# Projecting the next tile before the current one is normalized and stored

**Trace summary.** The page is one execution under the profiler, slowest core; times in us unless marked ns, Lnnn a source line. Parts: engine busy times, 40 slices in busy tenths (PEclk is TensorE's granted clock), DMA queues, the critical chain, the costliest instruction groups (busy, mean ns, idle before and its releaser), DMA issues.

```text
span 5701.7 us, 50497 instructions; the slowest of 8 cores (5678.0 to 5701.7 us)
## 1 busy us (share of the span) xinstructions
PE 4381.8 (77%) x19240; PEld 2068.1 (36%) x19240; DVE 1565.0 (27%) x2225; ACT 824.5 (14%) x1085; POOL 295.7 (5%) x64
## 2 busy tenths in 40 slices
PE   5565456887999865879998658799985597999764
PEld 2222222845444322354443214444432144444321
DVE  4444444123221212232212121322131313221213
ACT  2222222001110022011100210111011202110011
POOL 2232222000000000000000000000000000000000
PEclk8787778988999877889998778899987798999877
DMA  4444454321334311213352112233421121335310
GB/s 153 187 184 162 177 199 162 104 74 52 96 104 89 67 59 37 74 52 102 98 101 54 59 37 74 69 94 104 89 52 59 37 89 45 89 104 99 71 30 22
DMA packets 687391, 515.01 MB, mean 90 GB/s; under 512 B 272889, under 2 KB 653873, under 8 KB 673330
## 3 DMA queue, kind: packets, MB, share of 16 engines
q1 hardware_dynamic: 674482, 427.89, 27.1%
q10 hardware_dynamic: 10368, 75.50, 3.2%
q0 software_dynamic: 2304, 8.39, 0.4%
HBM read 427.85 MB, written 83.89 MB: 90 GB/s over the span
## 4 chain that ended last, share of the span: by engine, by line
PE 65%; DVE 10%; ACT 8%; DMA 6%; POOL 5%; issue 4%; DVEq 0%; ACTq 0%; SPq 0%; POOLq 0%
PE ps L182 65%; POOL wb L206 5%; ACT wb L201 2%; ACT sp L201 2%; DVE Hb L196 2%; DVE A L196 2%; DVE tb L196 2%; ACT Hb L201 1%; DVE on_ L196 1%; DMA wa<-wu 1%; DMA wa<-wg 1%; DMA wa<-wd 1%; DVE rq L196 1%; DVE ta L196 1%; ACT x L201 1%
## 5 line engine op out<-in xcount | busy, mean ns | idle before, releaser
L182 PE MATMUL ps<-hhb,wa 128*128 128x512 bf16 x3840 | 868.5, 384 | 11.3 <-DVE A L196 11.3
L182 PE MATMUL ps<-hhb 128*128 128x512 bf16 x2304 | 550.5, 405 | 422.4 <-DVE hhb L196 361.4
L182 PE MATMUL ps<-hhb,wb 128*128 128x512 bf16 x3840 | 851.0, 379 | 0.0
L182 PE MATMUL ps<-Hb,wb 128*128 128x512 bf16 x768 | 343.1, 617 | 337.6 <-DVE Hb L196 337.6
L182 PE MATMUL ps<-A,wa 128*128 128x512 bf16 (+2 forms) x2240 | 558.6, 412 | 53.3 <-DVE A L196 39.8
L182 PEld LDWEIGHTS ps<-hhb,wa 128*128 128x128 bf16 x3840 | 379.4, 99 | 476.9 <-issue 35.7
L182 PEld LDWEIGHTS ps<-hhb,wb 128*128 128x128 bf16 x3840 | 375.8, 98 | 453.0
L182 PEld LDWEIGHTS ps<-hhb 128*128 128x128 bf16 x2304 | 235.6, 103 | 738.4 <-issue 500.4
L182 PE MATMUL ps<-A,wb 128*128 128x512 bf16 (+1 forms) x1984 | 425.8, 376 | 2.6 <-DVE A L196 2.6
L182 PEld LDWEIGHTS ps<-A,wa 128*128 128x128 bf16 (+1 forms) x2240 | 248.8, 114 | 360.1 <-issue 145.4
L196 DVE TENSOR_TENSOR A<-A,ps 128x512 f32<-128x512 f32 x384 | 264.0, 688 | 217.3 <-PE ps L182 210.5
(11 more groups left out here) (121 smaller groups left out, 2876.0 us busy)
## 6 DMA issues: line engine op xcount, KB each, us to landing
stage<-xin SPq DMA_DIRECT2D x64, 512.0 KB, 12.8
wa<-h_wg SPq DMA_DIRECT2D x64, 512.0 KB, 4.2
wa<-l_wg SPq DMA_DIRECT2D x64, 512.0 KB, 5.4
wb<-h_wu SPq DMA_DIRECT2D x64, 512.0 KB, 4.3
wb<-l_wu SPq DMA_DIRECT2D x64, 512.0 KB, 5.5
wa<-wg SPq DMA_DIRECT2D x8, 2048.0 KB, 10.7
wa<-wu SPq DMA_DIRECT2D x8, 2048.0 KB, 10.6
wa<-wd SPq DMA_DIRECT2D x8, 2048.0 KB, 10.6
```

The lines of the kernel that those rows point to most:

```text
L182: last = ee.matmul(o, l, r, start=s, stop=p)
```

**Starting point.**

- time, median of 2 runs: 5698.53 us (5697.29 to 5699.77)
- profiled execution, its time: 5703.6 us
- its span on the slowest core (core 1): 5701.7 us
- TensorE matmul (PE) busy: 4381.8 us, 77%
- VectorE (DVE) busy: 1565.0 us, 27%
- ScalarE (ACT) busy: 824.5 us, 14%
- mean granted TensorE clock, core 1: 0.864
- chain that ended last: PE 65%, DVE 10%, ACT 8%, DMA 6%, POOL 5%

**Computes.**

```python
h = rmsnorm(x, attn_norm_w)
x = x + linear_attention(h, Wq, Wk, Wv, Wo, out_norm_w)   # chunks of 128, state S += k^T v
h = rmsnorm(x, mlp_norm_w)
x = x + silu(h @ Wgate) * (h @ Wup) @ Wdown
...
x = layernorm(x + attn_layer(x))
x = layernorm(x + (gelu((x @ U1) @ V1 + b1) @ U2) @ V2 + b2)
```

**Change tried.** The Q, K and V projections become a function `emit_qkv`, called once ahead of the loop and then at the end of each tile but the last: behind the statistics of the layer norm of `x1` and the mean squares of the next `x0`, and ahead of the normalizing (`apply_ln`) and the store. The mean squares go to a tile of their own, `rrep2`. The normalizing writes into `x1` instead of `A2`, and the store transposes from there. The weight halves of the projections go to `wb` first and then `wa`, where they went to `wa` first.

```diff
-        def stats_rms(src, srcres, rowbank, bcbank):
+        def stats_rms(src, srcres, rowbank, bcbank, dst="rrep"):
...
-            s_act(rowb, rowa, AF.Exp, scale=sb["cNH"][0:1, 0:1],
-                  reads=["mrep", "cNH"], writes=["rrep"])
+            rowd = ap(sb[dst], 0, [[512, 1], [1, 512]])
+            s_act(rowd, rowa, AF.Exp, scale=sb["cNH"][0:1, 0:1],
+                  reads=["mrep", "cNH"], writes=[dst])
...
+        def emit_qkv():
             for (nm, dst_off, dst_res, kind) in [
...
-                    buf = "wa" if (cb % 2 == 0) else "wb"
+                    buf = "wb" if (cb % 2 == 0) else "wa"
...
+        def emit_store(tl):
+            for c in range(CPT):
+                for kcg in range(2):
+                    bank = (c * 2 + kcg) % 4
...
+                    trs(items, reads=X1K + ["ident"], writes=[f"ps{bank}"])
+                    v_op("tensor_copy",
+                         aap(12288 + c * 1024 + kcg * 512, [[16384, 128], [1, 512]]),
+                         ps[bank][:, :], writes=["A3", f"ps{bank}"])
+                dma("G", ap(y_t, (tl * TT + c * 128) * D, [[D, 128], [1, D]]),
+                    aap(12288 + c * 1024, [[16384, 128], [1, 1024]]),
+                    reads=["A3"])
+
+        emit_loads(0)
+        emit_intr_xg(0)
+        stats_rms(sb["x0"], X0K, 4, 5, "rrep2")
+        emit_qkv()
+
+        for tl in range(NT):
...
             stats_ln(sb["x1"], X1K)
+            if tl + 1 < NT:
+                stats_rms(sb["x0"], X0K, 4, 5, "rrep2")
+                emit_qkv()
             apply_ln(sb["x1"], X1K,
-                     lambda kc: aap(8192 + kc * TT, [[16384, 128], [1, TT]]),
-                     ["A2"])
-
-            if tl + 1 < NT:
-                stats_rms(sb["x0"], X0K, 4, 5)
-
-            for c in range(CPT):
...
+                     lambda kc: sb["x1"][:, kc * TT:(kc + 1) * TT],
+                     X1K)
+            emit_store(tl)
```

More of the change, by code:

```diff
@@ L137, in build_nc @@
             ("rrep", [128, 512], F32), ("mrep", [128, 512], F32),
+            ("rrep2", [128, 512], F32),
             ("onesc", [128, 1], F32), ("onesr", [1, 128], F32),
@@ L301, in stats_rms @@
                   reads=["ceps", "cD"], writes=["mrep", f"ps{rowbank}"])
-            s_act(rowb, rowa, AF.Exp, scale=sb["cNH"][0:1, 0:1],
-                  reads=["mrep", "cNH"], writes=["rrep"])
-            mm([(ps[bcbank][:, :], sb["onesr"][:, :], rowb, True, True)],
-               reads=["onesr", "rrep"], writes=[f"ps{bcbank}"])
+            rowd = ap(sb[dst], 0, [[512, 1], [1, 512]])
+            s_act(rowd, rowa, AF.Exp, scale=sb["cNH"][0:1, 0:1],
+                  reads=["mrep", "cNH"], writes=[dst])
+            mm([(ps[bcbank][:, :], sb["onesr"][:, :], rowd, True, True)],
+               reads=["onesr", dst], writes=[f"ps{bcbank}"])
             items = []
@@ L308, in stats_rms @@
                 items.append((ps[rowbank][:, c:c + 1],
-                              ap(sb["rrep"], c * 128, [[512, 1], [1, 128]]),
+                              ap(sb[dst], c * 128, [[512, 1], [1, 128]]),
                               sb["onesr"][0:1, 0:1], True, True))
-            mm(items, reads=["onesr", "rrep"], writes=[f"ps{rowbank}"])
+            mm(items, reads=["onesr", dst], writes=[f"ps{rowbank}"])
             v_op("tensor_copy", sb["rcol"][:, :], ps[rowbank][:, 0:CPT],
                  writes=["rcol", f"ps{rowbank}"])
-            v_op("tensor_copy", sb["rrep"][:, :], ps[bcbank][:, :],
-                 writes=["rrep", f"ps{bcbank}"])
+            v_op("tensor_copy", sb[dst][:, :], ps[bcbank][:, :],
+                 writes=[dst, f"ps{bcbank}"])
         def stats_ln(src, srcres):
@@ L514, in hh_l @@
             return sb["hhb"][:, 4096 + kc * TT:4096 + (kc + 1) * TT]
-        emit_loads(0)
-        emit_intr_xg(0)
-        stats_rms(sb["x0"], X0K, 4, 5)
-        for tl in range(NT):
+        def emit_qkv():
             for (nm, dst_off, dst_res, kind) in [
@@ L525, in build_nc @@
                 for cb in range(2):
-                    buf = "wa" if (cb % 2 == 0) else "wb"
-                    q = WAQ if buf == "wa" else WBQ
+                    buf = "wb" if (cb % 2 == 0) else "wa"
+                    q = WBQ if buf == "wb" else WAQ
                     load_hl(nm, cb * 512, 512, KC, D, buf)
@@ L543, in build_nc @@
                                  aap(dst_off + oc * TT, [[16384, 128], [1, TT]]),
-                                 ps[bank][:, :], sb["rrep"][:, :], ALU.mult,
-                                 reads=["rrep"], writes=[dst_res, f"ps{bank}"])
+                                 ps[bank][:, :], sb["rrep2"][:, :], ALU.mult,
+                                 reads=["rrep2"], writes=[dst_res, f"ps{bank}"])
                     else:
@@ L563, in build_nc @@
                                  reads=["rcol"], writes=[dst_res, f"ps{bank}"])
+        def emit_store(tl):
+            for c in range(CPT):
+                for kcg in range(2):
+                    bank = (c * 2 + kcg) % 4
+                    items = []
+                    for j in range(4):
+                        kc = kcg * 4 + j
+                        items.append((ps[bank][:, j * 128:(j + 1) * 128],
+                                      ap(sb["x1"], kc * TT + c * 128, [[4096, 128], [1, 128]]),
+                                      sb["ident"][:, :]))
+                    trs(items, reads=X1K + ["ident"], writes=[f"ps{bank}"])
[10 more added lines that the diff above has]
+        for tl in range(NT):
             for c in range(CPT):
```

**After the run.** Slower: a run takes 0.62% more time than it did.

The changed kernel took 1.0062 times the time of the kernel before, 95% interval 1.0046 to 1.0078: on 5699 us that is 35 us more (26 to 44). That is about 5734 us; the forecast was 5722, between 5702 and 5740, and the time lies within its range. The profiled execution took 5729.05 us against 5703.6 us.

A forecast was written before the change was run, and what follows sets the result against it. Program order on TensorE and VectorE was taken to bound each tile boundary: 30.8 us lost behind less 24.9 won in front is 5.9, with 2 of clock 8, times three 24; 5698.5 + 24 = 5722 us, 8 in 10 between 5702 and 5740.

The forecast's parts named there:

- The gain in front: Between the layer norm's statistics and Q: normalizing (11.3 us) and store (13.6 us) leave, so projections start 24.9 us earlier.
- The loss behind: Between the last V eviction and K's first copy: 11.3 normalizing, about 1.2 first transposes, 18.3 store copies, 30.8 us unhidden.
- the 18.3: Store behind the projections: eight copies into one region, each pair waiting for the store before it, take 18.3 us.
- The unhidden normalizing: Behind the projections: VectorE's 16 normalizing operations, 11.3 us, leave the front and return there with nothing hiding them.
- The clock: K transposes and attention's first chunk start cold after the normalizing, TensorE at 0.50: estimated 2 us per boundary.
- The forecast 24 us: Whole kernel: 8 us slower at each of three boundaries; first projections and last tile's end unchanged.
- the main term: Per boundary: 24.9 us won in front against 30.8 us lost behind, net 5.9 us slower before the clock.
- The way to the other side: Store waits shorter away from weight loads, clock kept up in front: each boundary wins some 3 us, 5690; no chance given.

**Why the prediction was right.**

**Main cause: the change hides nothing, it moves unhidden work to a place where more of it is unhidden.** At a tile's end the store's eight copies wait for one another's transfers. Ahead of the projections the rest of that chain ran under Q's first matmuls; behind them attention waits for all of it. Measured per boundary: 24.2 us won in front (45.4 to 21.2 from the layer norm's means to the first Q eviction), 31.2 us lost behind (from the last V eviction to the first copy of K), 7 us net. Of the 24.2 us, 11.3 were normalizing and so 12.9 the store; of the 31.2 us, 12.6 are normalizing and 18.6 the store with its first transposes. So 5.7 of the 7 us are the part of the store that used to be hidden, and 1.3 are a slower normalizing.

Two runs take the unhidden work away again. With separate regions for the four row groups of the store, so that copies wait for no store, the changed kernel's boundary fell by 10.6 us, 32 us in all, and its time by 46 us, from 1.0062 to 0.9982 of the kernel before. With the normalizing put ahead of the projections again, and the store left behind them, two of the three boundaries fell by 11 and 10 us. But the waits between copies and stores are not all of what the change costs: in the kernel before, the same separate regions took 8.0 us off the boundary and 19 us off the time. With no waits in either kernel the changed order still costs 4.6 us per boundary (236.1 against 231.5), where it costs 7.2 with them. The two gains in time, 46 and 19 us, differ by 27 us, near the 35 us (26 to 44) that the change cost, but that proves little: only 8 of the 27 us lie at the boundaries, and the intervals leave room for about 10 to 44.

**The gain in front, forecast 24.9 us (11.3 of normalizing and 13.6 of store), measured 24.2 on average and 24.6 in the tile that was read.** Right: both engines work in program order, so taking the normalizing and the store out from between the statistics and Q brings Q forward by their full unhidden length.

**The loss behind, forecast 30.8 us, measured 31.2, by two errors that cancel.** The copies and their waits took 17.1 us, not 18.3. Why is open: no weight load crossed them in either place (in the kernel before, the last was issued at 4522.52, 48 us ahead of the first copy), and over all cores and boundaries they took 17.3 us instead of 17.6, so the 18.3 was a long case. The normalizing took 12.6 us, not 11.3: each multiplication now starts 0.79 us after the subtraction ahead of it and not 0.61. The code offers a reason that was not tested: every subtraction is now recorded as writing all eight parts of `x1`, from which the next multiplication reads.

**The unhidden normalizing.** That VectorE's 16 operations return unhidden behind the projections was right: they are 12.6 of the 31.2 us. Emitted behind the next tile's mean squares but ahead of Q, where TensorE has two free banks, they cost 1.7 us instead of 12.6, and the four cores that can be compared ended some 27 us earlier than in the changed kernel.

**The clock, forecast 2 us per boundary in attention, measured 0.1 there; 3.0 us appeared elsewhere.** The forecast had K's transposes and attention's first chunk run at half clock behind the pause, at a price of 2 us. This is the term that was wrong in its place and size. Attention's span went from 74.4 to 74.5 us. The changed kernel's windows on core 1, with the store's transposes from 4706 on and the first copy of K at 4724.22, show why:

```profile
4698.00:4706.00 8.00, 0.00 (x0) 0.50 1.06 348
4706.00:4712.00 6.00, 4.88 (x24) 0.64 0.27 106
...
4718.00:4724.20 6.20, 2.56 (x11) 0.50 0.21 85
4724.20:4728.00 3.80, 3.80 (x23) 0.59 0.34 138
4728.00:4732.00 4.00, 2.25 (x19) 1.00 0.02 4
```

The clock is at 1.2 GHz (0.50) after the pause, as forecast, and mostly at that level until K's transposes. From 4723.59 on 24 of these run in a row; VectorE's copies of K are no later for it, and the clock is back at 2.4 GHz (1.00) when attention's own matmuls come, at 4729.43. The other 9 us lie behind attention, in unchanged code. There the same program shows steps of some 3 us with the clock: from the end of attention to the next means core 0 needed 886.8 us and core 1 893.4 us in one execution. TensorE's windows, the output projection's start and, 395 to 405 us after the end of attention, the pause ahead of the down projection; core 0 first:

```profile
3653.28:3655.28 2.00, 2.00 (x11) 1.00 0.71 225
3655.28:3657.28 2.00, 2.00 (x12) 1.00 0.01 3
...
4044.28:4049.28 5.00, 1.71 (x8) 1.00 1.34 218
4049.28:4054.28 5.00, 4.95 (x24) 1.00 1.31 213
```

and the same two stretches on core 1:

```profile
3662.93:3664.93 2.00, 2.00 (x6) 0.50 0.88 282
3664.93:3666.93 2.00, 2.00 (x9) 0.78 0.01 5
...
4053.93:4058.93 5.00, 2.13 (x10) 0.94 1.36 221
4058.93:4063.93 5.00, 4.34 (x11) 0.50 1.37 218
```

The pauses are almost equal (TensorE idle for 4.4 and 4.2 us at the first, 3.5 us on both cores at the second), but on core 1 the clock comes back later at the first and falls after the second, and a window there holds 11 matmuls instead of 24. In tiles 2 and 3 the changed kernel took the slower way on 15 of 16 occasions (893 us or more), the kernel before on 2 of 16, with four more at 890. Where a pause falls against the clock's changes seems to decide it, which no run isolated; why the changed kernel's pauses fall badly so regularly stays open. The order of the weight buffers does not do it (put back: 1.0059, the stretch still 893 us), and neither does a mere shift (7 us of idle additions in the kernel before: the stretch at 887 us on most cores). With the separate regions in the changed kernel the stretch was back at 887 us. The Trainium skill, "TensorE: Matmul & The Clock Gate", section "What's actually happening", says that the window in which the chip judges activity runs freely and does not start with the kernel; by that, the same pause may keep or lose the clock, and the two cores above agree with it. The regularity does not follow from it alone: measured from Q's first matmul the clock rose after 3.9 to 4.7 us at all 24 boundaries of the changed kernel (3.4 to 4.7 in the kernel before), on cores whose spans differ by up to 22 us.

**The forecast 24 us against the measured 35 (26 to 44).** Averaged over the cores of the two profiled executions the change cost 28.7 us: 21 at the boundaries, forecast 18 without the clock; 9 in the later stretches of tiles 2 to 4, not forecast, less 2 in that of the first tile; 1.7 at the last tile's end, which the forecast left as it was and where the normalizing is slower too; and 1.6 less ahead of the first projections, by chance. The rest up to 35 us is scatter between cores and executions. So the main term was right, and that the total came as near as it did is in part luck: 6 us of clock in attention did not come, and 9 us elsewhere did.

**The way to the other side.** The strongest way to a faster kernel was that the store's waits would be shorter away from the weight loads, and that the clock would stay up in front. Its first premise was wrong, since no weight load crossed the store before either; the copies and waits were shorter by 0.3 us on average (1.2 in the tile that was read), where some 9 us were needed.

**What to carry to other kernels.**

Work that is emitted later is not hidden work: on engines that follow program order, ask which other engine will be busy with something needed while it runs, and add up the unhidden length in the old place and in the new one. A chain of copies that wait for one another's stores costs its full length wherever nothing covers it, and a region tracked too coarsely can be all that makes it a chain. Short VectorE work goes under matmuls for little if it is emitted just ahead of their first evictions, while free banks last: here 12.6 us of it cost 1.7.

**What the runs showed of the hardware.**

A store of 512 KB that takes 2.9 us from issue to landing alone took 8.6 us when it started beside 4 MB of weight loads, and the next copy waited 9.3 us for it instead of 3.6. The Trainium skill, "DMA: Bandwidth & Descriptors", section "Anatomy of one DMA — SWDGE (gpsimd) path", gives a transfer some 2 us of fixed cost plus its bytes at 436 GB/s; an estimate from that page is 3.2 us, near the 2.9 us of the undisturbed store.

A pause of TensorE can cost more than itself: 7.1 us of added pause ahead of the K transposes made attention 3.2 us longer, at a granted clock of 0.50 for the 7 us that followed. In the changed kernel TensorE was at 0.50 ahead of K's first copy too, but there 24 of K's transposes ran in a row under VectorE's copies until the clock was back, and attention was only 0.1 us longer.

VectorE's multiplications and subtractions of 128x512 follow each other after 0.61 or 0.79 us: 0.61 from a subtraction to a multiplication that reads nothing of it, 0.79 where the second reads what the first is recorded as writing. In the normalizing, 16 operations, that is 11.3 against 12.6 us. That the record is the reason was not tested.
